# GRU layer of a four-layer graph network: the dense update is moved ahead of the messages and stores x2 and h for the gathers behind it

### What does this kernel compute?

```python
x = x + _L1_gnn_ref(h, edge_attr_128, src, dst, ...)      # ends in a batch norm over nodes
h = jnp.maximum(_layernorm(x, axis=-1), 0.0)
x = x + _L2_gnn_ref(h, edge_index, edge_type_9, 100000, ...)
...
# _L2_gnn_ref, N_NODES = 100000 here
src_h = h[src] @ W_msg.T + b_msg
msg = src_h + edge_embed[jnp.clip(edge_type, 0, NUM_EDGE_TYPES)]
messages = jax.ops.segment_sum(msg, dst, num_segments=num_nodes)
h_new = _gru_cell(messages, h, W_ih, W_hh, b_ih, b_hh)
# _gru_cell: gi = x @ W_ih.T + b_ih ; gh = h @ W_hh.T + b_hh
# r = sigmoid(i_r + h_r); z = sigmoid(i_z + h_z); n = tanh(i_n + r * h_n); (1 - z) * n + z * h
```

### What does the change do?

The dense stage is put first. It keeps x2 and h of a group side by side in one buffer and stores it in a new DRAM table of 256 floats a node, besides the output that it wrote before. Messages gather only the h half (row 2 * src + 1 of the table seen as rows of 128 floats), so their batch-norm, layer-norm and rectifying work goes, and their pipeline gets two stages shorter. The edge GRU gathers x2 and h, drops the same work (GpSimd's power, several vector operations, the four rectifying activations), takes h straight from the gathered tile into TensorE's transposes, and is re-staged: the output of group i - 5 rather than i - 8 is finished in step i, scatters are issued at i - 6 rather than i - 9, and the sums over edges use two PSUM banks rather than one. The GRU's matrix products, its scatters and the numbers of gathers are unchanged.

```diff
 def messages
-                        nc.vector.tensor_tensor(t[u][:], x[u][:, :, D:2 * D], rows(m.Arow), ALU.mult).then_inc(s_t, 1)
-                        nc.vector.tensor_tensor(t2[u][:], t[u][:], rows(m.Brow), ALU.add).then_inc(s_t, 1)
-                        nc.vector.tensor_tensor(x2[u][:], t2[u][:], x[u][:, :, 0:D], ALU.add).then_inc(s_x2, 1)
-                        ln.stats(dve, f, i, u, [x2[u][:, c, :] for c in range(TILE)])
-                        ln.relu(h[v], [x2[v][:, c, :] for c in range(TILE)], v).then_inc(s_h, 1)
+            nc.scalar.activation(idx[w][:], m.i_src[:, bass.ds(g * TILE, TILE)], ACT.Copy, scale=2.0, bias=1.0).then_inc(s_i, 1)
-                    f.after(s_x2, i - 4)
-                    gather(pool, f, idx, s_i, i, u, m.XG, x_whole, s_g)
+                    f.after(s_T, i - 4)
+                    gather(pool, f, idx, s_i, i, u, m.X2H.rearrange("n (k f) -> (n k) f", k=2), h_whole, s_g)
 def gru, gpsimd
-                        f.after(s["h"], i - 5)
-                        Flow(pool, has).after(s["ve"], i - 1)
-                        nc.gpsimd.tensor_tensor(rs[v][:], ve[v][:], m.minus_half[0:np_, :], ALU.pow).then_inc(s["rs"], 1)
-                        f.after(s["x2"], i - 2)
-                        gather(pool, f, idx, s_i, i + 2, (u + 2) % 4, m.XG, x_whole, s_x)
-                    if has(i - 9):
-                        f.after(s["fin"], i - 9)
-                        scatter(pool, f, to, s_to, i - 9, (u - 9) % 4, m.out, out_whole, s_sc)
+                        f.after(s["fin"], i - 6)
+                        gather(pool, f, idx, s_i, i + 2, k, m.X2H, x_whole[w - k:w - k + 4], s_x)
+                    if has(i - 6):
+                        f.after(s["fin"], i - 6)
+                        scatter(pool, f, to, s_to, i - 6, (u - 6) % 4, m.out, out_whole, s_sc)
 def gru, tensor
+                    if has(i):
+                        f.landed(s_x, i, u % 4, 64)
+                        f.after(s["hT"], i - 1)
+                            last = nc.tensor.transpose(bT[:, c * span:(c + 1) * span], x[w][:, c, D:2 * D], m.ident[0:span, 0:span])
...
 def gru_dense, sync
+                    if has(i - 5):
+                        f.after(s["h"], i - 5)
+                        sp.dma_start(m.X2H[bass.ds(base_of(i - 5) + lo * TILE, ROWS - lo * TILE), :].rearrange("(p j) f -> p j f", j=TILE),
+                                     xh[w][lo:128]).then_inc(s_xh[w], 16)
 def network
+        m.X2H = nc.dram_tensor("x2_and_h", [m.N, 2 * D], F32, kind="Internal").ap()
         batch_norm(nc, m, a)
+        gru_dense(nc, m, a)
         messages(nc, m, a)
-        gru_dense(nc, m, a)
         gru(nc, m, a)
```

More of the change, by code:

```diff
@@ L2277, in _, with body @@
             def _(sp):
-                def load(f, i, u):
+                def body(i, u, has):
+                    f = Flow(sp, has)
                     f.after(s_one, i - 4)
@@ L2281, in load @@
                     sp.dma_start(trow[u][:], keys.to_broadcast([3 * TYPES, EG])).then_inc(s_ty[u], 16)
[L2283 to L2288, removed]
+                sweep(sp, 0, n, n - 1, body, back=4, ahead=0, special=0)
                 finish(sp, s_vo, n)
@@ L2294, in body @@
                     f = Flow(dve, has)
[L2295 to L2298, removed]
-                        nc.vector.tensor_tensor(t[u][:], x[u][:, :, D:2 * D], rows(m.Arow), ALU.mult).then_inc(s_t, 1)
-                        dve.wait_ge(s_t, 2 * i + 1)
-                        nc.vector.tensor_tensor(t2[u][:], t[u][:], rows(m.Brow), ALU.add).then_inc(s_t, 1)
-                        dve.wait_ge(s_t, 2 * i + 2)
-                        nc.vector.tensor_tensor(x2[u][:], t2[u][:], x[u][:, :, 0:D], ALU.add).then_inc(s_x2, 1)
-                        f.after(s_x2, i)
-                        ln.stats(dve, f, i, u, [x2[u][:, c, :] for c in range(TILE)])
-                        f.landed(s_ty, i, u)
-                        f.after(s_m, i - 4)
-                        nc.vector.tensor_scalar(one[u][:], trow[u][:], m.type_id[:], None, ALU.is_equal).then_inc(s_one, 1)
+                    f.landed(s_ty, i, u)
+                    f.after(s_m, i - 4)
+                    nc.vector.tensor_scalar(one[u][:], trow[u][:], m.type_id[:], None, ALU.is_equal).then_inc(s_one, 1)
                 clear_pads(nc, P, dve)
-                sweep(dve, 0, n, n, body, back=5, ahead=0, special=0)
+                sweep(dve, 0, n, n - 1, body, back=4, ahead=0, special=0)
             @block.scalar
@@ L2316, in body @@
                     f = Flow(act, has)
[L2317 to L2320, removed]
+                    if has(i + 4):
+                        f.landed(s_g, i, u, 64)
+                        index(i + 4, u)
                     if has(i - 1):
                         v = (u - 1) % 4
-                        f.after(ln.s_nb, i - 1)
-                        f.after(s_T, i - 5)
-                        ln.relu(h[v], [x2[v][:, c, :] for c in range(TILE)], v).then_inc(s_h, 1)
+                        f.after(s_T, i - 1)
+                        f.after(s_m, i - 5)
+                        nc.scalar.activation(hT[v][:], m.bank[v % 2][:, 0:EG], ACT.Copy).then_inc(s_hT, 1)
@@ L2332, in body @@
                     if has(i - 3):
                         v = (u - 3) % 4
[L2334 to L2341, removed]
+                        Flow(act, has, m).after(s_v, i - 3)
@@ L2343, in _ @@
+                        act.dma_start(value_tiles(m, i - 3), V_whole[v][:]).then_inc(s_vo[v], 16)
                 pads_clear(P, act)
                 for g in range(4):
-                    scalar_index(nc, m.i_src, idx, s_i, g, g)
-                sweep(act, 0, n, n + 3, body, back=7, ahead=4, special=0)
+                    index(g, g)
+                sweep(act, 0, n, n + 2, body, back=6, ahead=4, special=0)
             @block.tensor
@@ L2351, in body @@
                     f = Flow(pe, has)
[L2352 to L2355, removed]
+                    if has(i):
+                        f.landed(s_g, i, u, 64)
+                        f.after(s_hT, i - 2)
                         for c in range(TILE):
-                            last = nc.tensor.transpose(m.bank[v % 2][:, c * EP:(c + 1) * EP], h[v][:, c, :], m.ident[0:EP, 0:EP])
+                            last = nc.tensor.transpose(m.bank[u % 2][:, c * EP:(c + 1) * EP], h[u][:, c, :], m.ident[0:EP, 0:EP])
                         last.then_inc(s_T, 1)
[L2359 to L2363, removed]
+                    if has(i - 1):
+                        v = (u - 1) % 4
+                        f.after(s_hT, i - 1)
+                        f.after(s_one, i - 1)
+                        f.after(s_v, i - 3)
                         parts = [(slice(c * EP, (c + 1) * EP), m.bank[2 + v % 2][0:EP, c * D:(c + 1) * D]) for c in range(TILE)]
@@ L2369, in body @@
                         last.then_inc(s_m, 1)
[L2370 to L2374, removed]
+                    if has(i - 2):
+                        v = (u - 2) % 4
+                        f.after(s_v, i - 2)
+                        first_last_sums(nc, m, V[v], i - 2).then_inc(s_hl, 1)
+                sweep(pe, 0, n, n + 1, body, back=4, ahead=0, special=0)
     share_segments(nc, m, "G4_shared")
@@ L2383, in gru @@
     with Phase(m, "B5") as P:
-        x_whole = P.slots("x", [128, TILE, 2 * D])
+        x_whole = P.slots("x", [128, TILE, 2 * D], count=8)
         x = [t[0:np_] for t in x_whole]
-        xb, t, h = (P.slots(k, [np_, TILE, D], count=2) for k in ("xb", "gA", "h"))
-        x2 = P.slots("x2", [np_, TILE, D], count=8)
         out_whole = P.slots("out", [128, TILE, D])
@@ L2390, in gru @@
         P.padded += [t[96:128] for t in out_whole]
[L2391 to L2394, removed]
+        hT, z, nT = (P.slots(k, [128, W]) for k in ("hT", "z", "n"))
+        r, rn, dT, q, hn, hnm = (P.slots(k, [128, W], count=2) for k in ("r", "rn", "d", "q", "hnew", "rnm"))
         s_x, s_o, s_sc = P.sems("x_in"), P.sems("out"), P.sems("scattered")
-        names = ("xb", "t", "x2", "st", "mv", "ve", "rs", "nb", "h", "T", "hT", "r_sum", "z_sum", "gates", "r", "z", "rn", "n", "d", "q", "hnew", "back", "fin")
+        names = ("T", "hT", "r_sum", "z_sum", "gates", "r", "z", "rn", "t2", "n", "d", "q", "hnew", "back", "fin")
         s = {k: P.sem(k) for k in names}
-        bT, bB = m.bank[0:2]
-        bR, bZ, bN, bI, bA = m.bank[2:7]
+        bT, bB, bR, bZ, bN, bI = m.bank[0:6]
+        bA = m.bank[6:8]
         V, krow, S = (P.slots("V", [128, TILE, D]), P.slots("krow", [128, EG]), P.slots("S", [EP + 2, EG]))
         agg, idx, to = P.slots("agg", [128, EG]), P.slots("idx", [128, TILE], I32), P.slots("to", [128, TILE], I32)
-        hnm = P.slots("rnm", [128, W], count=2)
-        s["t2"] = P.sem("t2")
         s_V, s_k = P.sems("V"), P.sems("k")
         s_sel, s_agg, s_ac, s_i, s_to = (P.sem(k) for k in ("sel", "agg", "aggcopy", "idx", "to"))
-        rows = lambda w: w[0:np_, :].unsqueeze(1).to_broadcast([np_, TILE, D])
```

(151 more changed lines are left out.)

64 lines of the change are left out of this document (25 added, 39 removed).

### What does the profiler show before the change?

The page is one execution under the profiler, slowest core; times in us unless marked ns, Lnnn a source line. Parts: engine busy times, 40 slices in busy tenths (PEclk is TensorE's granted clock), DMA queues, the critical chain, the costliest instruction groups (busy, mean ns, idle before and its releaser), DMA issues. The chain is left out here.

```text
span 5936.1 us, 109947 instructions
## 1 busy us (share of the span) xinstructions
PE 4546.6 (77%) x24681; PEld 3377.0 (57%) x24851; DVE 4002.2 (67%) x15228; ACT 2957.0 (50%) x6894; POOL 3686.2 (62%) x3909
## 2 busy tenths in 40 slices
PE   3894956668998998735767745989999997777675
PEld 1573644446686687634655523876666664333675
DVE  4884855555785687844358737759999997666552
ACT  0494755553684585533211100548888884444432
POOL 0466667760570372075777831758888877887587
PEclk9997977779999999955999978559999997889897
DMA  3363546668887887854677678544444444443564
GB/s 104 125 212 108 184 150 210 207 197 266 279 290 251 283 292 257 294 148 151 234 222 156 129 168 220 157 139 171 171 171 171 171 143 150 123 126 107 128 120 65
DMA packets 701876, 1075.70 MB, mean 181 GB/s; under 512 B 101651, under 2 KB 384517, under 8 KB 701340
## 3 DMA queue, kind: packets, MB, share of 16 engines
q1 hardware_dynamic: 528090, 833.70, 42.6%
q0 software_dynamic: 137600, 175.02, 14.3%
q10 hardware_dynamic: 36000, 64.94, 2.9%
HBM read 652.09 MB, written 443.26 MB: 185 GB/s over the span
## 5 line engine op out<-in xcount | busy, mean ns | idle before, releaser
L1097 POOL DMA_INDIRECT G_x<-node_table,G_idx x400 | 396.3, 991 | 569.1 <-ACT G_idx L1083 448.0
L1097 POOL DMA_INDIRECT G_V<-layer_rows,G_idx x400 | 381.5, 954 | 124.1 <-issue 111.8
L1126 PE MATMUL bank<-first_last_indicators,G_V 125*128 (+1 forms) x1600 | 273.3, 293 | 179.5 <-DVE G_V L1774 179.4
L1126 PEld LDWEIGHTS bank<-first_last_indicators,G_V 125*128 125x128 f32 x1600 | 277.5, 261 | 183.6 <-issue 130.9
L1954 POOL DMA_INDIRECT node_table<-H_out,H_idx x200 | 324.3, 1622 | 91.8 <-issue 56.9
L1954 POOL DMA_INDIRECT out<-O_out,O_idx x200 | 316.7, 1583 | 104.0 <-issue 59.9
L1474 PE MATMUL bank<-B_S,B_V 127*128 127x125 f32 x2000 | 290.9, 291 | 80.0 <-DVE B_S L1450 37.4
L2726 ACT ACTIVATE P_h<-P_x,P_nb,P_rs 128x128 f32<-128x128 f32 x784 | 320.2, 479 | 0.0
L1474 PEld LDWEIGHTS bank<-B_S,B_V 127*128 127x128 f32 x2000 | 261.0, 203 | 100.7 <-issue 74.9
L2645 POOL TENSOR_TENSOR P_gA<-P_x,bn_scale 128x512 f32<-128x512 f32 x196 | 250.7, 1279 | 65.8 <-DMA P_x<-node_table 42.2
L1078 POOL COPY G_idx<-i_tb 128x4 int32 (+1 forms) x100 | 20.8, 209 | 428.1 <-POOLq L257 427.6
(11 more groups left out here) (486 smaller groups left out, 14848.4 us busy)
## 6 DMA issues: line engine op xcount, KB each, us to landing
P_x<-node_table SPq DMA_DIRECT2D x196, 512.0 KB
B_V<-values SPq DMA_DIRECT2D x250, 256.0 KB, 4.5
BN_g<-node_table SPq DMA_DIRECT2D x195, 256.0 KB
out<-P_out SPq DMA_DIRECT2D x195, 256.0 KB
node_table<-G_xg SPq DMA_DIRECT2D x97, 512.0 KB
values<-G_V SPq DMA_DIRECT2D x150, 256.0 KB
layer_rows<-A_a SPq DMA_DIRECT2D x100, 256.0 KB, 3.2
layer_rows<-B_rows SPq DMA_DIRECT2D x100, 256.0 KB
```

What stands on the lines that cost most here:

```text
L1097: pool.indirect_dma_start(out=rows[u][:, c, :], out_offset=None, in_=table, in_offset=bass.IndirectOffsetOnAxis(ap=idx[u][:, c:c + 1], axi ...
L1126: last = nc.tensor.matmul(m.bank[7][:, bass.ds((i * TILE + c) * 2, 2)], V[0:EP, c, :], m.ind[0:EP, bass.ds(i * TILE + c, 1), :].rearrange( ...
```

### How long did it take before?

| | |
|---|---|
| Time, median of 3 runs | 5942.0 us (5934.94 to 5949.29) |
| Profiled execution | 5937.81 us, span 5936.1 us |
| Busy share of the span | PE 77%, PEld 57%, DVE 67%, ACT 50%, POOL 62% |
| Mean granted TensorE clock | 0.868 |
| DMA | 1075.70 MB, mean 181 GB/s |

### What happened to the run time?

New time over old: 0.9846, so faster.

The kernel after takes 5850.73 us (median of 4 runs, 5848.18 to 5856.56) against 5942.39 us before (4 runs): a ratio of 0.9846, 95% interval 0.9834 to 0.9858, or 91.7 us less. The profiled execution has a span of 5848.6 us at a mean clock of 0.873, so 87.5 us less than the span before.

A forecast was written before the change was run, and what follows sets the result against it. GpSimd was taken to bound the edge GRU, GpSimd and TensorE about equally the messages, TensorE the dense stage. Terms -62 - 10 - 8 + 10 = -70 us gave 5,872 us, range 5,835 to 5,925.

The forecast's parts named there:

- the largest term: Edge GRU: GpSimd sets the cycle, and taking its power operation away gives back 62 us over 50 groups.
- the power operation: Edge GRU: its removal takes 1.25 us off GpSimd's 12.02 us cycle, 62 us over 50 groups.
- the drain: Edge GRU: a pipeline three groups shorter saves 10 us in the drain.
- the messages: Messages: gathers and TensorE's work stay, 250 us or more; only fill and drain shrink, perhaps 8 us.
- The store in the dense stage: Dense stage: 0.52 MB more stored a group should fit, about 285 GB/s; 10 us allowed for contention and tail.
- The feared low clock: Edge GRU behind the messages stays at clock 0.5: 170 us more, kernel about 6,100 us; chance of slower 0.08.

### Why was the prediction right, and where its terms were off?

The forecast was 5,872 us with a range of 5,835 to 5,925, and the kernel takes 5850.7 us against 5942.4. The direction was right, the time lay within the range, and the reason given for the largest term was the true one, but the gain was 92 us where 70 were forecast. That the edge GRU gave 70.2 us where the forecast had 72 for it is partly luck: its two terms, the power operation and the drain, were both too large, and a term that it did not have, faster gathers, made up for them. Of the 22 us that the forecast fell short, the messages account for 17 and the dense stage for 6, less 2 in the edge GRU.

**The main cause.** The gain comes from GpSimd, which bounds the edge GRU in both kernels. From its first gather to its last scatter that stage took 601.5 us before and 531.3 after, 70.2 of the 91.7 us. GpSimd's power operation went (54.0 us busy), and its 200 gathers fell from 1105 to 984 ns each (24.2 us), less about 9 us of idle time that came in. The gathers got faster because the change took away vector operations that held them. The messages gave another 24.9 us, more than half of it by faster gathers too. Leaving out the power operation alone in the old kernel brought 54.6 us (5889.0 us); putting it alone back into the new one cost 37.6 us (5888.3 us). The part of the power operation thus needs neither the shorter pipeline nor the lighter vector load.

**The power operation was priced at 1.25 us a cycle, 62 us: too much.** That was the distance from its start to the first gather behind it. Without the operation the 0.30 us of issue that precedes any gather come back, and in the new pipeline a wait of 6 us for the vector engine's output shows. Putting the operation back into the new kernel and leaving it out of the old one put the term between 38 and 55 us; the second figure includes 6 us by which the indirect DMAs got shorter when their places moved.

**A term was missing: the gathers issue faster once the vector work is gone.** The prediction counted vector work as off the path, since the engine had slack. It did, but its `tensor_tensor` operations with both inputs in SBUF held GpSimd's issue of indirect DMAs. Three of them and four `bn_stats` a group, put back into the messages, raised the gathers from 958 to 1272 ns and the kernel to 5911.2 us; the same operations with one input in PSUM left them at 954 ns and the kernel at 5850.8 us. This term is 24.2 us of the edge GRU and 13.4 us of the messages (200 gathers in 251.3 us, 264.7 before), by the traces. In the trace before, the messages' gathers that began inside one such operation lost 13.4 us in all, and those of the edge GRU that began in its back-to-back pair lost 22.7. These amounts are read from the traces and not reproduced by a run: three such operations and four `bn_stats` a group, put back into the edge GRU in one run of three without a gap, cost 68.5 us. How much is lost depends on where the vector operations fall.

**The messages were priced at 8 us, for a shorter fill and drain, and gave 25.** The drain gave 11.5 us by the traces (36.1 to 24.6 us from the last gather to the store of the shared sums), near the forecast, and the faster gathers the other 13.4. The forecast took their time as fixed, since neither the number of gathers nor TensorE's work gets less. That halved rows alone bring nothing was right: with whole rows of 1,024 bytes the new kernel's gathers took 957 ns.

**The drain of the edge GRU was priced at 10 us and gave nothing.** GpSimd issues with hardly a pause from the stage's first gather to its last scatter in both kernels: 400 indirect DMAs either way. A shorter pipeline only changes which groups the gathers and scatters in a row belong to, and the one wait it changed was 6 us longer.

**The store in the dense stage was priced at 10 us, and that stage is 4.2 us longer** (891.6 to 895.8 us from the first to the last product with x). TensorE stayed busy for 600 of 600 us at full clock while the DMA rate went from 170 to 284 GB/s, at a share of 0.89. Past the stage's start nothing waited for its loads.

**The feared low clock did not come.** The way to a slower kernel was that the edge GRU, now right behind the messages, would stay at their clock of 0.5 and take 170 us more. The messages did run at a clock of 0.50 again, with TensorE busy for 49.9 of 50 us. But the edge GRU behind them had a granted clock of 0.79 in its first 40 us and 0.97 in the next 70, and 0.88 in its middle. The 1.2 GHz level did not persist, and TensorE was busy for 77.3 of 100 us there.

### What carries over to other kernels?

Where an engine issues without a pause, count its own instructions, and price one that goes by the cycle without it, with the issue gap that comes back; a shorter pipeline gives such a stage no drain. Slack on the vector engine does not make its work free when GpSimd issues indirect DMAs on the path: keep `tensor_tensor` with two SBUF inputs out of that stage, or let one input come from PSUM, and where neither is possible don't let several follow each other without a gap. Storing an intermediate once, in a stage with DMA to spare (170 to 284 GB/s for 4 us here), can pay for the recomputation in every gather behind it.

### What did the runs show of the hardware?

A vector `tensor_tensor` with both inputs in SBUF can hold an indirect DMA's issue on GpSimd for as long as such operations follow each other without a gap (49 of 50 held gathers in the messages with three of them put back): 2.67 us in place of 0.95 for one gather, which ended 0.84 us after the last of three. A gap of 0.03 us between two operations was enough for a held gather to go on, in the messages of the kernel before. Not each gather that overlaps such an operation is held: 47 gathers there that had begun 0.15 to 0.34 us before one took 0.95 to 0.96 us. So what is held lies at the start of a gather. The mean rose from 958 to 1272 ns with three such operations for every four gathers, and stayed at 954 ns with one input in PSUM. Scatters are held too: 1218 ns in place of 1040 with the three operations in the edge GRU.

The Trainium skill, SBUF — State Buffer, section "Who interferes with whom", says that a vector instruction with at most one SBUF input, outside the two-port modes, does not contend with GpSimd; the run with PSUM inputs agrees, at 954 ns. The same section says that two SBUF inputs contend only with GpSimd instructions that read SBUF, and infers that this spares descriptor generation for a DMA. Here the issue of indirect gathers was not spared, at 1272 ns. Each of them reads its row numbers from SBUF, and a gather that had got past its start ran on beside such operations. Both would fit a hold on that read and none on the writing of descriptors, but which of the two comes first in a gather no run here shows.
